# Tie counts in a graph kernel: 16 blocks over a list of tied edges in place of 49 blocks over all edges

## The edit

The edges whose source occurs more than once (the count by source, XS[:, :, INFO + 2], is over 1.5) are listed for each partition: each such edge gets a key of its distance from the end of the row times 512 plus a digit, and searches for the eight largest (`max`, `match_replace`) write them in order into `hi_t` and `lo_t`, 8 at a time, 64 in all. The tie blocks then go over this list: 16 blocks in one row where 14 were. The counts found are put back to the edges' columns in `placed`, 4 list entries at a time, behind the propagation step's first rows. A flag says whether any partition has over 64 such edges; if so, three engines also run the list's rest, 33 blocks. All blocks in the later loops are gone.

```diff
@@ -60,14 +60,8 @@
 TIES = COLS // TIE
-TIE_LIVE = 14
-TIE_OWN = 11
-TIE_SECOND = 3
-TIE_X1 = TIE_LIVE
-TIE_H1 = TIE_X1 + CHUNKS
-TIE_LATE = TIE_H1 + CHUNKS
-TIE_EARLY = TIE_LATE + TIE_OWN
-TIE_ROUNDS = TIE_EARLY + TIE_SECOND
+TIED = 64
+TIED_TIES = TIED // TIE
 TIE_GROUPS = 3 + TIE // 2 + 1
@@ -88,7 +82,7 @@
 def gnn_kernel(nc, x, src, dst, edge_attr, W1, b1, W2, b2, w_spline, w_gat, fc_w, fc_b, bias, out):
-    assert sum(DENSE) == DSTEPS and BW % CHUNK == 0 and TIES == TIE_ROUNDS + STEPS - 3
+    assert sum(DENSE) == DSTEPS and BW % CHUNK == 0
     dense0 = [sum(DENSE[:i]) for i in range(len(DENSE) + 1)]
@@ -150,12 +144,12 @@
         last_c = sb("last_live", [P, F])
-        groups_i = sb("live_groups", [P, 2], I32)
+        groups_i = sb("live_groups", [P, 3], I32)
         groups2_i = sb("second_groups", [P, 2], I32)
...
         above = sb("levels_above", [P, 2, len(LEVELS[0])])
-        ends = sb("row_ends", [P, 2])
+        ends = sb("row_ends", [P, 3])
         sm = sb("small", [P, 8])
@@ -172,6 +166,9 @@
         tied_within = key_p
+        hi_t = sb("tied_high_digit", [P, 200])
+        lo_t = sb("tied_low_digit", [P, 200])
+        column_end = sb("columns_end", [P, 1])
         hi_s = sb("src_high", [P, COLS])
@@ -616,22 +613,22 @@
             tied_turned(0, 0)
-            for k in range(TIE_LIVE):
-                tie(k, k % 2)
+            for k in range(TIED_TIES):
+                tie(k, k % 2, k == TIED_TIES - 1)
+            crowded = act.value_load(groups_i[0:1, 2:3], min_val=1, max_val=P + 1)
+            with act.If(crowded > 1):
+                tied_high(TIED_TIES, 0)
+                tied_turned(TIED_TIES * TIE_GROUPS, 0)
+                for k in range(TIED_TIES, TIES):
+                    tie(k, k % 2, k == TIES - 1)
             for c in range(CHUNKS):
-                tie(TIE_X1 + c, (TIE_X1 + c) % 2)
                 turned(7 * HID, 4 * P, c * 2 + (lin0["x1"] + 1))
...
                 norm(P, c + (ln0["h1d"] + 1), CHUNK)
-            for c in range(CHUNKS):
-                tie(TIE_H1 + c, (TIE_H1 + c) % 2)
+            with act.Fori(0, CHUNKS) as c:
                 norm(P, c + (ln0["h1s"] + 1), CHUNK)
-            for k in range(TIE_LATE, TIE_EARLY):
-                tie(k, k % 2)
-            for k in range(TIE_EARLY, TIES):
-                tie(k, k % 2, k == TIES - 1)
             def sums_masked(c):
@@ -761,9 +758,9 @@
-            def tied_settled(k):
-                pe.wait_ge(S["tied_kept"], (k + 1) * TIE_GROUPS + TIE_STARTS)
+            def tied_settled(ties):
+                pe.wait_ge(S["tied_kept"], ties * TIE_GROUPS)
@@ -862,7 +859,8 @@
                 nc.tensor.matmul(psY[:, 1:2], fwd[:, :], ends[:, 1:2], start=True, stop=True, skip_group_check=True)
-                nc.tensor.matmul(psY[:, 512:513], ones[:, :], ends[:, 0:1], start=True, stop=True).then_inc(S["carry_ready"], 1)
+                nc.tensor.matmul(psY[:, 513:514], ones[:, :], ends[:, 2:3], start=True, stop=True, skip_group_check=True)
+                nc.tensor.matmul(psY[:, 512:513], ones[:, :], ends[:, 0:1], start=True, stop=True, skip_group_check=True).then_inc(S["carry_ready"], 1)
@@ -872,35 +870,30 @@
             tied_turn(0, 0, 0, False)
-            for k in range(TIE_LIVE):
-                tie(k, k % 2, k == 0)
-            tied_settled(TIE_LIVE - 1)
+            for k in range(TIED_TIES):
+                tie(k, k % 2, k == 0, k == TIED_TIES - 1)
+            tied_settled(TIED_TIES)
+            crowded = pe.value_load(groups_i[0:1, 2:3], min_val=1, max_val=P + 1)
+            with pe.If(crowded > 1):
+                tied_turn(TIED_TIES, 0, TIED_TIES * TIE_GROUPS, False)
+                for k in range(TIED_TIES, TIES):
+                    tie(k, k % 2, False, k == TIES - 1)
+                tied_settled(TIES)
             turn_row(7)
             for c in range(CHUNKS):
-                tie(TIE_X1 + c, (TIE_X1 + c) % 2)
-                tied_settled(TIE_X1 + c)
                 lin(P, CHUNK, "w2", c * 2 + (lin0["x1"] + 1))
...
             lin(P, 1, "w2", lin0["x1carry"] + 1)
-            for k in range(TIE_H1, TIE_LATE):
-                tie(k, k % 2)
             carry_row(9, seg["d", "fwd"], last_c[:, :], F)
             carry_row(10, seg["d", "fwd"], XS[:, COLS - 1, 0:F], F)
-            for k in range(TIE_LATE, TIE_EARLY):
-                tie(k, k % 2)
             carry_row(11, fwd_c, last_c[:, :], F)
-            tied_settled(TIE_EARLY - 1)
             live_counts(12, fwd_c)
             carry_row(13, fwd_c, last_c[:, :], F)
-            for k in range(TIE_EARLY, TIE_ROUNDS):
-                tie(k, k % 2)
-            tied_settled(TIE_ROUNDS - 1)
             turn_row(14)
             carry_row(15, fwd_c, last_c[:, :], F)
-            for k in range(TIE_ROUNDS, TIES):
-                tie(k, k % 2, False, k == TIES - 1)
-                carry_row(k - TIE_ROUNDS + 16, fwd_c, last_c[:, :], F)
+            for r in range(STEPS - 3):
+                carry_row(r + 16, fwd_c, last_c[:, :], F)
             k = STEPS + 13
@@ -1403,8 +1396,8 @@
                     at = slice(t, t + 1) if isinstance(t, int) else ds(t, 1)
-                    TS(tie_hot[:, half, u, 0:AH], iota_hi[:, :], hi_s[:, at], None, ALU.is_equal)
-                    i = TS(tie_hot[:, half, u, AH:], iota_lo[:, :], lo_s[:, at], None, ALU.is_equal)
+                    TS(tie_hot[:, half, u, 0:AH], iota_hi[:, :], hi_t[:, at], None, ALU.is_equal)
+                    i = TS(tie_hot[:, half, u, AH:], iota_lo[:, :], lo_t[:, at], None, ALU.is_equal)
                 i.then_inc(S["tied_hot"], 1)
@@ -1490,6 +1483,7 @@
                 v.tensor_copy(sm[:, 2:3], psY[:, 512:513])
+                TS(groups_i[:, 2:3], psY[:, 513:514], 1.0, None, ALU.add)
                 D()
@@ -1536,6 +1530,13 @@
+            tied = tied_before
+            TS(tied[:, :], XS[:, :, INFO + 2], 1.5, None, ALU.is_gt)
+            D()
+            v.tensor_reduce(ends[:, 2:3], tied[:, :], AX.X, ALU.add)
+            D()
+            TS(ends[:, 2:3], ends[:, 2:3], TIED + 0.5, None, ALU.is_gt)
             TS(over, key_s[:, :], N - 0.5, None, ALU.is_lt)
@@ -1581,10 +1582,91 @@
             signal("own_kept")
+            columns_left = dig
+            def to_the_end():
+                TS(columns_left[:, :], iota_e[:, :], -1.0, column_end[:, 0:1], ALU.mult, ALU.add)
+                D()
+            def listed(a0, a1):
+                for t in range(a0, a1, 8):
+                    v.max(hi_t[:, t:t + 8], hi_s[:, :])
+                    v.max(lo_t[:, t:t + 8], lo_s[:, :])
+                    D()
+                    v.match_replace(hi_s[:, :], hi_t[:, t:t + 8], hi_s[:, :], 0.0)
+                    v.match_replace(lo_s[:, :], lo_t[:, t:t + 8], lo_s[:, :], 0.0)
+                    D()
+                a1 = min(a1, COLS)
+                at = slice(a0, a1)
+                left, none, number = tied_left[:, at], first_free[:, 0:a1 - a0], first_free[:, COLS:COLS + a1 - a0]
+                v.tensor_copy(DI[:, at], hi_t[:, at])
+                v.tensor_copy(SI[:, at], lo_t[:, at])
+                D()
+                TS(bit_at[:, at], DI[:, at], 9, None, ALU.logical_shift_right)
+                TS(SI[:, at], SI[:, at], 511, None, ALU.bitwise_and)
+                TS(DI[:, at], DI[:, at], 511, None, ALU.bitwise_and)
+                D()
+                v.tensor_copy(left, bit_at[:, at])
+                v.tensor_copy(hi_t[:, at], DI[:, at])
+                v.tensor_copy(lo_t[:, at], SI[:, at])
+                D()
+                TS(none, left, 0.0, None, ALU.is_equal)
+                STT(number, hi_t[:, at], float(BW), lo_t[:, at], ALU.mult, ALU.add)
+                D()
+                STT(number, none, float((1 << BITS) - 1), number, ALU.mult, ALU.add)
+                TS(hi_t[:, at], hi_t[:, at], -float(AH // 2), None, ALU.add)
+                TS(lo_t[:, at], lo_t[:, at], -float(BW // 2), None, ALU.add)
+                D()
+                v.tensor_copy(SI[:, at], number)
+                STT(hi_t[:, at], none, -1000.0, hi_t[:, at], ALU.mult, ALU.add)
+                STT(lo_t[:, at], none, -1000.0, lo_t[:, at], ALU.mult, ALU.add)
+                D()
+            tied_left, bit_at = roots[:, GCN_S, :], idx_pos
+            first_free = staged[:, 1, 0:2 * COLS]
+            TS(column_end[:, :], iota_e[:, 0:1], float(COLS), None, ALU.add)
+            D()
+            to_the_end()
+            for digit, half in ((hi_s, AH // 2), (lo_s, BW // 2)):
+                STT(digit[:, :], columns_left[:, :], 512.0, digit[:, :], ALU.mult, ALU.add)
+                D()
+                STT(digit[:, :], digit[:, :], float(half), tied[:, :], ALU.add, ALU.mult)
+            D()
+            listed(0, TIED)
             tied_hots(0, 0)
             D()
-            for k in range(TIE_LIVE):
-                tie(k, k % 2, k == 0)
+            for k in range(TIED_TIES):
+                tie(k, k % 2, k == 0, k == TIED_TIES - 1)
```

(41 more changed lines are left out.)

## What the kernel has to compute

```python
edge_index = jnp.stack([src, dst])
h = jnp.maximum(_layernorm(x), 0.0)
x = x + _L0_gnn_ref(h, edge_index, W1, b1, W2, b2)      # two GCN convolutions
h = jnp.maximum(_layernorm(x), 0.0)
x = x + _L1_gnn_ref(h, src, dst)                        # ten steps of propagation
h = jnp.maximum(_layernorm(x), 0.0)
x = x + _L2_gnn_ref(h, edge_attr_2, weight, edge_index) # spline convolution, 4x4 basis
h = jnp.maximum(_layernorm(x), 0.0)
x = x + _L3_gnn_ref(h, edge_index, w, fc_w, fc_b, bias) # attention, 4 heads
# src = randint(25000 draws from 0..99999); dst likewise, then both sorted by dst
```

## Baseline

| | before |
|---|---|
| median of 3 runs | 3684.84 us |
| profiled execution | 3681.88 us, its span 3680.0 us |
| VectorE (DVE) busy | 2061.4 us, 56% |
| GpSimd (POOL) busy | 2465.9 us, 67% |
| TensorE (PE) matmul busy | 1246.9 us, 34% |
| ScalarE (ACT) busy | 449.4 us, 12% |
| chain that ended last | POOL 50%, issue 20%, DVE 12%, PE 9% |
| lookup of a tie block (L1425) | 196 times, first at 980.7 us, last at 2246.2 us |
| matmuls of the lookups (L731) | 784 times, 228.6 us |

### Profiler output for the unedited kernel

How to read it: one execution, slowest core, us unless ns; L and a number is a source line. 1 busy time by engine, 2 the same in 40 slices (tenths; PEclk the granted TensorE clock), 3 DMA queues, 4 the chain that set the end, 5 groups by cost and what they waited for, 6 DMA issues and landing times.

```text
span 3680.0 us, 25382 instructions
## 1 busy us (share of the span) xinstructions
PE 1246.9 (34%) x5454; PEld 773.4 (21%) x5454; DVE 2061.4 (56%) x4429; ACT 449.4 (12%) x1006; POOL 2465.9 (67%) x2319
## 2 busy tenths in 40 slices
PE   7936325425685440221643142000014402212320
PEld 2225324324443230110321021000014302211110
DVE  9958757757754347658655243400038855326770
ACT  2012101102342110110221010000001100000000
POOL 1027777747777746773865664877777787777777
PEclk9955555555686665555765565555557755555665
DMA  7243222201101101111210111100010021000000
GB/s 232 67 183 78 59 24 49 62 6 63 31 7 17 17 19 44 27 22 49 86 21 17 18 19 48 43 12 15 14 52 12 12 40 49 13 12 11 11 11 11
DMA packets 163529, 145.51 MB, mean 40 GB/s; under 512 B 107002, under 2 KB 147780, under 8 KB 161975
## 3 DMA queue, kind: packets, MB, share of 16 engines
q1 hardware_dynamic: 89718, 110.92, 9.0%
q0 software_dynamic: 73664, 33.16, 6.8%
HBM read 56.56 MB, written 88.45 MB: 39 GB/s over the span
## 4 chain that ended last, share of the span: by engine, by line
POOL 50%; issue 20%; DVE 12%; PE 9%; DMA 4%; DVEq 3%; ACT 1%; POOLq 1%; SPq 0%
POOL arena L963 26%; POOL arena L993 6%; POOL live_rows L954 6%; POOL t_pair L1072 5%; PE wide L685 4%; POOL out_dram L1067 3%; POOL out_dram L1091 2%; DVE arena L2089 1%; DMA t_x<-arena 1%; PE turned L771 1%; PE products L779 1%; POOL second_rows L1021 1%; DVE arena L1154 1%; DMA node_rows<-arena 1%; DVEq L1103 1%
## 5 line engine op out<-in xcount | busy, mean ns | idle before, releaser
L963 POOL DMA_INDIRECT arena<-t_x,lookup_i x392 | 445.1, 1136 | 180.0 <-issue 119.2
L963 POOL DMA_INDIRECT arena<-node_rows,src_i x196 | 204.6, 1044 | 287.6 <-DMA node_rows<-arena 228.2
L731 PE MATMUL wide<-arena 128*128 128x392 bf16 x784 | 228.6, 475 | 391.9 <-DVEq L1420 366.4
L1067 POOL DMA_INDIRECT out_dram<-arena,out_dst_i x196 | 236.6, 1207 | 84.3 <-issue 58.2
L954 POOL DMA_INDIRECT live_rows<-live_payload,index_i x196 | 216.3, 1103 | 100.5 <-issue 62.1
L771 PE MATMUL turned<-identity,staged 128*128 128x128 f32 (+1 forms) x302 | 76.5, 426 | 571.4 <-DVEq L1106 570.5
L1091 POOL DMA_INDIRECT out_dram<-arena,index_i x196 | 200.8, 1024 | 66.7 <-issue 64.5
L963 POOL DMA_INDIRECT arena<-t_x,src_i x196 | 201.9, 1030 | 61.6 <-issue 59.4
L963 POOL DMA_INDIRECT arena<-node_rows,dst_i x196 | 200.2, 1022 | 61.7 <-issue 59.4
L1072 POOL DMA_INDIRECT t_pair<-arena,place_i x196 | 192.5, 982 | 62.4 <-issue 62.4
L963 POOL DMA_INDIRECT arena<-t_gcn,lookup_i x196 | 192.0, 979 | 61.6 <-issue 61.6
(11 more groups left out here) (457 smaller groups left out, 4221.3 us busy)
## 6 DMA issues: line engine op xcount, KB each, us to landing
node_rows<-arena SPq DMA_DIRECT2D x2, 7056.0 KB, 26.8
arena<-in_x_dram SPq DMA_DIRECT2D x28, 448.0 KB, 3.3
out_dram<-arena SPq DMA_DIRECT2D x28, 448.0 KB, 2.5
t_x<-arena SPq DMA_DIRECT2D x4, 3136.0 KB, 17.0
t_own<-arena SPq DMA_DIRECT2D x2, 3528.0 KB, 20.0
staged<-in_x_dram SPq DMA_DIRECT2D x14, 448.0 KB
t_second<-arena SPq DMA_DIRECT2D x2, 3136.0 KB, 22.0
t_x<-staged SPq DMA_DIRECT2D x14, 448.0 KB, 2.5
```

The lines of the kernel that those rows point to most:

```text
L731: i = nc.tensor.matmul(psB[2 + u % 2][:, 0:BW], tie_turned[:, u, j * P:(j + 1) * P], part[:, half, j * BW:(j + 1) * BW], start=j == 0 and ...
L963: pool.indirect_dma_start(cols(t), None, table, offs(t, i)).then_inc(chunk_sem[c], 16)
L1067: pool.indirect_dma_start(out, offs(t, idx_outd), B[:, t, :], None, bounds_check=N - 1, oob_is_err=False).then_inc(scat, 16)
```

## On the chip

The kernel now needs 10.0% more time.

| | before | after |
|---|---|---|
| median | 3683.99 us (4 runs, 3679.95 to 3686.53) | 4052.57 us (4 runs, 4048.71 to 4054.73) |
| ratio to before | 1 | 1.1000, 95% interval 1.0981 to 1.1020 |
| span of the profiled execution | 3680.0 us | 4046.9 us |

A forecast was written before the change was run, and what follows sets the result against it. VectorE feeding GpSimd's indirect gathers was taken as the bound, so rounds behind a stage's last gather count. Gains of 35.5 us, less about 1.8 and perhaps 4 us added, gave net 30 us: 3655 us, range 3643 to 3676.

The forecast's parts named there:

- the draw gives about 43 per partition, so I hold it unlikely: Branch before the first block loop: one partition holding over 64 tied edges was held unlikely; slower got 0.06.
- The price named for that case: If one partition holds over 64 tied edges: 33 more rounds of 10.3 us before the first block, about 4050 us.
- The three gains: Rounds removed behind both block loops' last gathers and before the kept rows: 13.3, 9.7 and 12.5 us, sum 35.5 us.
- The round between the first loop's last two chunks, with TensorE's late product: First block loop: a bare round of 9.3 us, plus 4.0 us from TensorE's product coming late, comes back.
- The round between the second loop's last two chunks: Second block loop: the round between the last two blocks, 1676.44 to 1686.09, 9.7 us, comes back.
- The eleven rounds behind the second loop: GpSimd waits 16.07 us for the kept rows; less some 3.5 us for the last gather, 12.5 us come back.
- GpSimd's slowing by VectorE's added work: Added on the path: perhaps 4 us, as gathers of about 1 us stretch beside some of VectorE's operations.
- Small operations ahead of the scatter: Added on the path: a few small operations with drains ahead of the counting, about 1.8 us.
- The search and the two more opening rounds: Searches and two extra opening rounds, some 50 us, run under GpSimd's scatter and first gather.

## Review

### Why the prediction was wrong

**The main cause.** The branch for crowded partitions is run, and not because of the data's real ties. The arrays are filled up to 25,088 slots with 88 edges of source 100,000, the count by source sees 88 of them, and the test for a count over 1.5 takes them all. They share the last partition, which so goes over the list's 64 entries, and one flag governs all 128 partitions. With the fillers alone taken out of the test, the same kernel took 3658.48 us instead of 4052.57 us; with the list's length 112 it still ran all 49 blocks (4021.54 us), with 120 it ran 30 and no branch (3746.51 us). So the fullest partition holds between 113 and 120 entries that count as tied. As no partition is over 64 once the fillers are out, it is the fillers' own, the last: 88 fillers and 25 to 32 real edges. (The kernels with lengths 112 and with all rounds in front, below, were timed once each.)

**The step that failed** was the one that put the branch aside: "the draw gives about 43 per partition, so I hold it unlikely". It counted the edges that the reference draws and left out those that the kernel adds. All of the forecast of 3655 us, its range of 3643 to 3676 us and the 0.88 for faster rested on the branch not being run. The price named for that case, 4050 us, came within 3 us of the 4052.57 us, but that can't be credited to its working. The only term given was 33 rounds of 10.3 us, 340 us, which on top of 3655 makes 3995 us; the other 55 us have no source. Measured, the branch put 463.5 us of VectorE's time ahead of the first loop (rounds, search, placing and pauses: the first chunk's copy starts at 1634.21 us instead of 1170.71 us in the kernel without fillers), and 71.7 us of that fell into waits for the first gather, as the loop ended only 391.8 us later.

**Where the time goes once it is run.** Before, 35 of the 49 rounds stood among the loops and the steps, mostly in waits for GpSimd's gathers. In the branch, 33 rounds at 10.3 us (339.0 us) stand ahead of the first loop in program order, together with a search of 30.0 us and a placing of 94.3 us. Most of it lies behind the only transfer that could have covered it: GpSimd had the first loop's gather out by 1339 us and then waited 446.3 us. The loop ended 384.0 us later. With the kernel before and only its rounds moved into one row in front, the loop ended 234.6 us later and the kernel took 3892.2 us; so the lost hiding place is 234.6 of the 384.0 us, and the searches, the placing and the waits between them are 149.4 us. The stages up to the last gather of own rows gave back 17.6 us and left 366.4 us; at the end it is 366.9 us by the spans.

**The three gains and the added work**, point by point. Two of the gains show in the changed kernel itself and all three in the one without fillers:

- The round between the first loop's last two chunks, with TensorE's late product, forecast 13.3 us: in the kernel without fillers the last two chunks took 37.6 us instead of 50.8, 13.3 us less, and the product was waited for 2.84 us instead of 6.79.
- The round between the second loop's last two chunks, forecast 9.7 us: 6.9 us in the changed kernel, where VectorE now waits 2.80 us for GpSimd's last gather. In the kernel without fillers it waits 2.75 us, and the 8.5 us won there contain some 1.6 us by which the loop's gathers went out in less time (274.9 us from the first to the last, against 276.5 us before and 276.4 us in the changed kernel). The last chunk's rows were taken to be ready, and they weren't quite.
- The eleven rounds behind the second loop, forecast 12.5 us: 10.7 us in the changed kernel, where GpSimd waits 2.12 us instead of 16.07. The placing takes part of it back: from the first gather of the propagation to the first gather of own rows by source GpSimd took 154.4 us before, 143.8 us in the changed kernel and 138.2 us with all rounds in front, where nothing is placed. So the placing beside the gathers costs 5.6 us. The prediction had put 4 us for all of GpSimd's slowing by VectorE's added work; if the 2.5 us lost in the first gather of the kernel without fillers are counted to it, it is 8.1 us, a term sized at half.
- Small operations ahead of the scatter, forecast 1.8 us: its first transfer went out 0.7 us later in the changed kernel than before (809.01 against 808.30 us) and its last 1.6 us later (1087.30 against 1085.66 us).
- The search and the two more opening rounds, put at some 50 us and taken to be covered by GpSimd's transfers: they took 36 us (15.4 us of search, two rounds of 10.3 us) and were covered. In the kernel without fillers VectorE still waits 19.14 us for the gather ahead of the last chunk but one of the first loop.

With fillers out the kernel took 3658.48 us, 23.7 us less than the kernel before beside it, where 30 us had been forecast. By the spans it is 21.6 us: 2.9 us lost by the time that the scatter's last rows go out (the lines added to take the fillers out are part of it), 2.5 us lost in the first gather, 13.3, 8.5 and 10.4 us won, some 0.3 us lost up to the scatter of the rows for the order by source, and 4.8 us lost behind that, in stages that the change doesn't touch. From that scatter's last row to the end the kernel before took 976.0 us, the changed one 977.2 us and the one without fillers 980.7 us, in the slowest of its four executions (3660.22 us). What sets this difference wasn't looked into.

**Said of contention.** GpSimd was forecast to be stretched by VectorE's added work. The Trainium skill, "SBUF — State Buffer", section "Who interferes with whom", states that VectorE and GpSimd share one pair of ports, that a `tensor_scalar` can enter a mode that takes it, if its operands meet the conditions, and that the other engine is then blocked for the whole instruction. The placing's trace shows a small stretch, and no such blocking: beside a group of four `tensor_scalar` (1.28 us together) a gather takes 1.03 us where one alone takes 0.94 us, 0.09 us more and less than one of the four. The larger stretch, to 1.24 us, falls on the gathers beside the group's three `tensor_tensor`, and a few gathers beside either stay at 0.94 us.

### What to carry to other kernels

Before trusting that a fallback isn't taken, count what the kernel really holds, fillers included: here 88 edges of constant padding lifted one partition to between 113 and 120 ties where the draw gives about 43, and a flag taken over all partitions is as bad as the worst one. Price the fallback as a likely case unless a row shows otherwise, above all where it runs ahead of the stage that others wait for. And work that lies in waits costs nothing until it is gathered in one row: moving 35 rounds out of the waits cost 210 us with no other change, and going through 16 rounds in place of 49, with the search and the placing paid, won only 24.

### What the runs showed of the hardware

One search step of VectorE over 196 columns is cheap and steady. In the changed kernel a search for the eight largest and the replacement take 0.37 and 0.35 us, with a load of 0.09 us between, and a step on both digits takes 1.53 us; 64 entries cost 12.6 us. Timeline, VectorE, of the changed kernel:

```profile
976.47 0.37 DVE L1595 MAX8 tied_high_digit<-src_high 128x8 f32<-128x196 f32 x1
976.75 0.35 DVE L1596 MAX8 tied_low_digit<-src_low 128x8 f32<-128x196 f32 x1
977.18 0.09 DVE L1598 MATCH_VALUE_LOAD src_high<-tied_high_digit,src_high 128x8 f32 x1
977.25 0.35 DVE L1598 MATCH_REPLACE8 src_high<-tied_high_digit,src_high 128x196 f32<-128x196 f32 x1
```

A branch that is not run may not be free either: in the kernel without fillers VectorE stands still 8.88 us between its last block and the next work, for the last counts, the loaded flag and the jump together, against 5.17 us in the kernel with all rounds in front, which has the same wait and no flag. The 3.7 us between them weren't divided into flag and jump, and here they lay in a wait for a gather.

Single gathers of GpSimd take far longer beside VectorE's long operations, up to 12.49 us where one alone takes 0.94 us. In the changed kernel (timeline, VectorE, then GpSimd):

```profile
2113.53 15.27 DVE L1810 SCALAR_TENSOR_TENSOR arena<-head_d,carry,arena 128x196 f32<-128x196 f32 x32
2128.88 6.69 DVE L1812 TENSOR_TENSOR arena<-arena,prop_scale 128x6272 f32<-128x6272 f32 x1
...
2136.07 6.69 DVE L1816 TENSOR_TENSOR arena<-arena 128x6272 f32<-128x6272 f32 x1
2142.88 3.43 DVE L1818 COPY arena<-arena 128x6272 f32<-128x6272 f32 x1
...
2151.58 0.57 DVE L1651 TENSOR_TENSOR staged<-staged 128x392 f32<-128x392 f32 x1
...
2153.10 1.28 DVE L1649 TENSOR_SCALAR staged<-digit_f,roots,tied_in_earlier_blocks 128x196 f32<-128x196 f32 x4
```

```profile
2115.70 1.12 POOL L986 DMA_INDIRECT arena<-t_prop,live_src_i  x1 [0.30 <-issue]
2117.13 12.49 POOL L986 DMA_INDIRECT arena<-t_prop,live_src_i  x1 [0.30 <-issue]
2129.92 6.47 POOL L986 DMA_INDIRECT arena<-t_prop,live_src_i  x1 [0.30 <-issue]
2136.69 9.73 POOL L986 DMA_INDIRECT arena<-t_prop,live_src_i  x1 [0.30 <-issue]
...
2151.72 1.24 POOL L986 DMA_INDIRECT arena<-t_prop,live_src_i  x1 [0.30 <-issue]
2153.27 1.03 POOL L986 DMA_INDIRECT arena<-t_prop,live_src_i  x1 [0.30 <-issue]
```

The gather of 6.47 us lies beside a multiplication of 6.69 us and ends 0.8 us behind it. That of 9.73 us lies beside another operation of 6.69 us and the copy of 3.43 us behind it, and ends with the copy, which reads one tensor only. The 12.49 us lie beside a row of 32 operations of 0.48 us, but a gather ahead of it beside the same row took 1.12 us. The gathers of 1.24 and 1.03 us lie beside the placing, the one over its `tensor_tensor`, the other over its `tensor_scalar`. The Trainium skill, "SBUF — State Buffer", section "Who interferes with whom", says that an operation of VectorE with two inputs in SBUF contends with a GpSimd instruction that reads SBUF. The 6.47 us fit that, if GpSimd's gather reads its indices there, but no run here took the second input away, and the copy shows that two inputs aren't the whole account.
